# Weighting two key tiles back to back, with values of 17 columns a head

### Which function is being tuned?

```python
h = layernorm(x) * (1 + ca) + sa
q, k, v = split(h @ w_qkv.T + b_qkv)             # 16 heads of 16
scores = einsum('bhqd,bhkd->bhqk', q, k) / sqrt(16) + causal
out = einsum('bhqk,bhkd->bhqd', softmax(scores), v)
x = x + ga * (out @ w_out.T + b_out)
x = x + gb * experts(layernorm(x) * (1 + cb) + sb)
```

### Which lines change?

Weightings are kept back until two tiles are formed, and then follow each other in TensorE's queue. `probs` gets four slots where it had three, and ScalarE waits for a slot accordingly. The values of a head take 17 columns in `v_sb`, without the zeros; the rows of bank 6 that are thus no longer written are zeroed once by VectorE. The planner's own times for a weighting change too.

```diff
+VW = HD + 1
+BURST, SWITCH_TIME = 2, 230
...
-            if weigh is not None:
-                fill(weigh[3])
-                plan.append(("weigh", weigh[0], weigh[1]))
-                tensor(HG * weigh[2] * 234 / QB, weigh[3])
-                if weigh[0] < n:
+            if len(weigh) == BURST:
+                fill(weigh[-1][3])
+                tensor(SWITCH_TIME, weigh[0][3])
+                for of_n, of_kt, of_width, formed in weigh:
+                    plan.append(("weigh", of_n, of_kt))
+                    tensor(HG * of_width * 216 / QB, formed)
+                if weigh[0][0] < n:
                     plan.append(("heads_out", n - 1))
                     scalar = max(scalar, now + TO_READER) + 480
-            weigh = (n, kt, width, scalar + TO_WRITER + (MASK_TIME if kt >= b * TB else 0))
+                weigh = []
+            weigh.append((n, kt, width, scalar + TO_WRITER + (MASK_TIME if kt >= b * TB else 0)))
...
-        v_sb = sb1("v_sb", [P, NT, H, CT], F32)
-        probs = sb1("probs", [P, 3, HG, QB], F32)
+        v_sb = sb1("v_sb", [P, NT, H, VW], F32)
+        probs = sb1("probs", [P, PR, HG, QB], F32)
...
-            link(pool.memset(v_sb[:, :, :, :], 0.0))
-            pool.memset(v_sb[:, :, :, HD:HD + 1], 1.0).then_inc(v_zeroed, 1)
+            pool.memset(v_sb[:, :, :, HD:VW], 1.0).then_inc(v_ones, 1)
...
-                    if h == 0 and s >= 3:
-                        act.wait_ge(weighted, s - 2)
-                    act.activation(probs[:, s % 3, h, 0:width], of_ring(*ev)[:, 0:width], ACT.Exp)\
+                    if h == 0 and s >= PR:
+                        act.wait_ge(weighted, s - PR + 1)
+                    act.activation(probs[:, s % PR, h, 0:width], of_ring(*ev)[:, 0:width], ACT.Exp)\
...
+                if not first:
+
+                    dve.wait_ge(mods_read, 3)
+                    dve.memset(bank[VALUE_BANK][:, :], 0.0).then_inc(value_bank_zeroed, 1)
...
-                    mm = pe.matmul(bank[VALUE_BANK][CT * h:CT * (h + 1), lo:QB], v_sb[:, kt, g * HG + h, :],
-                                   probs[:, s % 3, h, 0:QB - lo], start=first, stop=last,
+                    mm = pe.matmul(bank[VALUE_BANK][CT * h:CT * h + VW, lo:QB], v_sb[:, kt, g * HG + h, :],
+                                   probs[:, s % PR, h, 0:QB - lo], start=first, stop=last,
                                    skip_group_check=True)
```

More of the change, by code:

```diff
@@ L233, in project @@
                 parts_at[split[0]] = now + SPLIT_TIME
-    weigh = None
+    weigh = []
     beside = [ev for k in range(TAIL_TILES + TAIL_LAG + 1) for ev in tail_slot(k, 0, TAIL_TILES)]
@@ L274, in attention_plan @@
                     ring.append(vector[-1])
-            if weigh is not None:
-                fill(weigh[3])
-                plan.append(("weigh", weigh[0], weigh[1]))
-                tensor(HG * weigh[2] * 234 / QB, weigh[3])
-                if weigh[0] < n:
+            if len(weigh) == BURST:
[5 more added lines that the diff above has]
+                if weigh[0][0] < n:
                     plan.append(("heads_out", n - 1))
                     scalar = max(scalar, now + TO_READER) + 480
-            weigh = (n, kt, width, scalar + TO_WRITER + (MASK_TIME if kt >= b * TB else 0))
+                weigh = []
+            weigh.append((n, kt, width, scalar + TO_WRITER + (MASK_TIME if kt >= b * TB else 0)))
             project()
     plan += beside
-    plan.append(("weigh", weigh[0], weigh[1]))
-    plan.append(("heads_out", weigh[0]))
-    plan.append(("turn_heads", weigh[0]))
+    plan += [("weigh", n, kt) for n, kt, width, formed in weigh]
+    plan.append(("heads_out", weigh[0][0]))
+    plan.append(("turn_heads", weigh[0][0]))
     for k in range(TAIL_TILES, NT + TAIL_LAG + 1):
@@ L389, in sb1 @@
             return attention.enter_context(nc.sbuf_tensor(name, shape, dt))
+        PR = BURST + 2
         stacks = sb1("stacks", [P, 2, 2, HG, S], BF16)
         hT = sb1("hT", [P, DT, S], F32)
-        v_sb = sb1("v_sb", [P, NT, H, CT], F32)
-        probs = sb1("probs", [P, 3, HG, QB], F32)
+        v_sb = sb1("v_sb", [P, NT, H, VW], F32)
+        probs = sb1("probs", [P, PR, HG, QB], F32)
         early = probs[:, :, :, :].rearrange("p a b c -> p (a b c)")
@@ L447, in layer @@
         pool_chain = sem("pool_chain")
-        v_zeroed = sem("v_zeroed")
+        v_ones = sem("v_ones")
+        value_bank_zeroed = sem("value_bank_zeroed")
         c_exp = sem("c_exp")
@@ L765, in _ @@
                         pool.wait_ge(ring_read_a, exps(n, kt))
-                        d = probs[:, s % 3, :, 0:P]
+                        d = probs[:, s % PR, :, 0:P]
                         pool.affine_select(out=d, in_=d, compare_op=ALU.is_ge, fill=0.0, base=0,
@@ L1011, in values @@
                 if b == 0:
-                    dve.wait_ge(v_zeroed, 1)
+                    dve.wait_ge(v_ones, 1)
                     dve.wait_ge(mods_read, 2)
@@ L1310, in weigh_values @@
                 first, last = kt == key_tiles(n % NB)[0], kt == key_tiles(n % NB)[-1]
+                if first and n == 0:
+                    pe.wait_ge(value_bank_zeroed, 1)
                 if first and n >= 1:
```

### Where does the old version spend its time?

How to read it: one execution, slowest core, us unless ns; L and a number is a source line. 1 busy time by engine, 2 the same in 40 slices (tenths; PEclk the granted TensorE clock), 3 DMA queues, 4 the chain that set the end, 5 groups by cost and what they waited for, 6 DMA issues and landing times.

```text
span 752.1 us, 12244 instructions
## 1 busy us (share of the span) xinstructions
PE 670.8 (89%) x4290; PEld 370.7 (49%) x4290; DVE 547.9 (73%) x1431; ACT 454.9 (60%) x962; POOL 156.5 (21%) x230
## 2 busy tenths in 40 slices
PE   4686889899999999999999999998995189999994
PEld 3565544353333443333333333343634089999994
DVE  6753778898988986888898899963635457777762
ACT  1423446467777766776778777767782256666651
POOL 6000223132211233114322303110105201211122
PEclk9969779799999999999999999999998579999997
DMA  7326224633007033006800005000105464565100
GB/s 252 99 70 167 40 54 105 161 85 71 1 1 169 1 85 85 2 1 159 291 1 2 1 24 201 1 27 2 57 2 197 138 171 140 199 197 190 50 23 19
DMA packets 42112, 66.54 MB, mean 88 GB/s; under 512 B 3822, under 2 KB 31985, under 8 KB 41466
## 3 DMA queue, kind: packets, MB, share of 16 engines
q1 hardware_dynamic: 39746, 59.44, 28.5%
q0 software_dynamic: 2304, 6.31, 2.3%
HBM read 39.36 MB, written 26.78 MB: 88 GB/s over the span
## 4 chain that ended last, share of the span: by engine, by line
PE 75%; DVE 9%; ACT 6%; issue 4%; DMA 2%; POOL 2%; SPq 1%; DVEq 0%; POOLq 0%; ACTq 0%
PE bank L1316 17%; PE bank L1366 15%; PE bank L1394 14%; PE bank L1500 9%; PE bank L1483 8%; PE bank L1261 4%; ACT probs L872 3%; PE bank L1419 1%; PE bank L1466 1%; DVE chunk_max L1119 1%; DVE masked L1125 1%; PE bank L1443 1%; PE bank L1290 1%; PE bank L1299 1%; ACT qk_sb L822 1%
## 5 line engine op out<-in xcount | busy, mean ns | idle before, releaser
L872 ACT ACTIVATE probs<-bank 128x512 f32<-128x512 f32 (+3 forms) x640 | 294.5, 541 | 91.1 <-PE bank L1394 89.6
L1119 DVE TENSOR_REDUCE chunk_max<-bank 128x1 f32<-128x512 f32 x384 | 251.2, 685 | 34.4 <-PE bank L1366 32.9
L1366 PE MATMUL bank<-stacks 96*128 96x512 bf16 (+3 forms) x640 | 197.4, 362 | 4.1 <-DVE chunk_max L1125 2.1
L1394 PE MATMUL bank<-stacks 104*128 104x512 bf16 (+3 forms) x640 | 186.4, 353 | 6.0 <-ACT probs L872 2.1
L1316 PE MATMUL bank<-probs,v_sb 128*32 128x512 f32 (+3 forms) x1280 | 151.9, 547 | 1.8 <-POOL probs L767 1.7
L1125 DVE CUSTOM_DVE_ANT_0 masked<-bank,causal 128x128 bf16<-128x128 f32 (+3 forms) x256 | 120.6, 484 | 19.9 <-PE bank L1366 19.2
L1366 PEld LDWEIGHTS bank<-stacks 96*128 96x128 bf16 x640 | 55.0, 98 | 145.7 <-DVE chunk_max L1119 78.4
L767 POOL TENSOR_SCALAR_AFFINE_SELECT probs<-probs 128x512 f32<-128x512 f32 x64 | 40.6, 634 | 303.9 <-ACT probs L872 303.7
L1394 PEld LDWEIGHTS bank<-stacks 104*128 104x128 bf16 x640 | 62.0, 100 | 72.8 <-ACT probs L872 22.4
L1500 PE MATMUL bank<-w_split,acts 128*128 128x256 f32 x576 | 79.2, 283 | 0.0
L1500 PEld LDWEIGHTS bank<-w_split,acts 128*128 128x128 f32 x576 | 73.8, 189 | 1.5 <-issue 0.7
(11 more groups left out here) (143 smaller groups left out, 542.5 us busy)
## 6 DMA issues: line engine op xcount, KB each, us to landing
stacks<-qk_rows SPq DMA_DIRECT2D x6, 1536.0 KB, 12.1
w_raw<-w_in SPq DMA_DIRECT2D x8, 1024.0 KB, 5.0
w_raw<-w_down SPq DMA_DIRECT2D x8, 1024.0 KB, 8.1
qk_rows<-part SPq DMA_DIRECT2D x32, 192.0 KB, 2.9
slot_rows<-empty SPq DMA_DIRECT2D x1, 5140.0 KB, 29.3
slots_sb<-slot_rows SPq DMA_DIRECT2D x8, 514.0 KB, 4.1
qk_rows<-part SPq DMA_DIRECT2D x32, 128.0 KB, 2.4
stacks<-qk_rows SPq DMA_DIRECT2D x8, 384.0 KB, 4.5
```

The source lines that it names most:

```text
L872: act.activation(probs[:, s % 3, h, 0:width], of_ring(*ev)[:, 0:width], ACT.Exp)\
L1119: dve.tensor_reduce(to, src[:, 0:QB], AX.X, ALU.max).then_inc(max_read, 1)
L1366: pe.matmul(bank[MAX_BANKS[u % 3]][:, 0:width], stack(g, 0)[0:KR, h, q0:q0 + P], stack(g, 1)[0:KR, h, c * QB:c * QB + width], start=True, ...
L1394: pe.matmul(of_ring(*ev)[:, 0:QB - lo], stack(g, 1)[0:KR + MR, h, kt * P:(kt + 1) * P], stack(g, 0)[0:KR + MR, h, b * QB + lo:(b + 1) * QB ...
```

### How long did it take before?

| What | Value |
|---|---|
| median of 3 runs | 754.14 us (751.66 to 759.69) |
| the profiled execution's own span | 752.1 us |
| TensorE (PE) busy | 670.8 us, 89% |
| VectorE (DVE) busy | 547.9 us, 73% |
| ScalarE (ACT) busy | 454.9 us, 60% |
| GpSimd (POOL) busy | 156.5 us, 21% |
| weighting (L1316), 1280 records | 151.9 us busy on PE |
| weighting's share of the chain that ended last | 17% |
| first and last weighting record | 87.5 and 563.7 us |
| memset of `v_sb` on POOL (L711), once | 6.9 us |

### What happened to the run time?

New time over old: 1.0491, so slower.

The kernel became slower: 791.79 us (median of 4 runs, 787.2 to 793.38) against 754.64 us for the kernel before (median of 4 runs), a ratio of 1.0491 with a 95% interval of 1.0457 to 1.0524. That is 37 us more; the prediction was 741 us.

What follows compares the result with a forecast made beforehand. The prediction took TensorE to set the time where the change acts: 80 pairs at 0.22 us save 18 us, less 5 us not kept, giving about 741 us, in a range of 733 to 751 us.

Steps and rivals of the forecast that it cites:

- TensorE sets the time in the middle of the attention: Mid-attention: TensorE busy 99.19 and 99.27 us of two 100 us stretches, VectorE 87 to 89 us, ScalarE 73 us.
- A pair saves 0.22 us of TensorE's queue, 18 us over 80 pairs: TensorE's queue: two weightings hold it 2.18 us, a pair 1958 ns by the planner's constants; 160 tiles, so 80 pairs.
- The memset and the zeroed bank are small: The 6.9 us memset runs early on GpSimd, away from the chain of waits; zeroing one bank costs VectorE under 1 us.
- A microsecond off TensorE's queue is one off the end, less 5 us for VectorE: Mid-attention savings reach the end if VectorE and ScalarE keep up; 5 us off for VectorE's banks and TensorE's not-full first 100 us.
- The strongest way to the other side: Burst starves VectorE, maxima fall behind, TensorE's queue waits 0.3 us at 80 pairs: about 760 us; slower by over 1%: 0.07.

### Why was the prediction wrong?

The forecast was 741 us, 13 us under the kernel before; the kernel took 791.79 us, 37 us over it. The main cause: two weightings in a row keep TensorE from filling VectorE's three banks for 1.9 us, VectorE runs dry, and it can't take in the rest of the period what it missed. With the new layout and the order of events held as it was, pairs alone took the kernel from 750.35 to 780.61 us; with VectorE's reductions of full tiles cut to half their columns, the same pairs cost 8.5 us instead of 30.3 us. The second cause is the order that the planner in the kernel writes for pairs. It costs 27 us when the weightings are taken apart again (777.7 us for 750.35 us in the old order). The costs overlap, and the kernel with both takes 791.79 us.

In the kernel as changed the two can't be told apart by its waits. TensorE waited 18.1 us in total for VectorE to free a bank with pairs in the old order, but only 5.7 us here. Its planner puts a maximum in only where it reckons a bank to be free, so the maxima come later in the order instead, and most of the delay (about 33 us more than before) stands ahead of the scores.

Step by step:

- *TensorE sets the time in the middle of the attention.* Right for the kernel before: with weightings one at a time, cutting VectorE's full-tile maxima to half their columns moved the time only from 750.35 to 748.08 us.
- *A pair saves 0.22 us of TensorE's queue, 18 us over 80 pairs.* Right: a full pair held the queue for 1.93 us where two single weightings held it for 2.18 us, and with pairs in the old order all weightings together took about 17 us less. The Trainium skill, TensorEngine Tiling (Array Packing), section Key Properties, says that a change of the tiling mode drains the engine, while a change of tile within a mode does not. The trace is in line with that: one change in and one out saved gave 0.25 us.
- *The memset and the zeroed bank are small.* Right: the new layout with single weightings took 750.35 us, 0.4% under the kernel before.
- *A microsecond off TensorE's queue is one off the end, less 5 us for VectorE.* This step failed. It read VectorE's 87 to 89 us in 100 as if the free time could be used at any moment. But VectorE works only on what lies in its banks. Its idle time ahead of the maxima grew from 54 to 101 us, and its busy share in the middle fell to 78 us in 100 instead of rising to 90. With pairs in the unchanged order the maxima came about 33 us later in all and the scores about 7 us (counted from the start of one TensorE record to the start of the next, beyond the usual spacing): in place of the 5 us taken off, some 40 us, against the 17 us that the weightings saved.
- *The strongest way to the other side: a wait of 0.3 us at each pair, 24 us against 18 us saved, about 760 us.* The right mechanism, sized too small, and all outcomes slower by over 1% were given 7%. The maxima alone came 33 us later, where it had 24 us of waits. The delay of the scores and the new order were not in it.
- *What was left out: the order.* The diff changes the planner, and the prediction didn't ask what order would come out. The planner places a maximum only when, by its own reckoning, one of the three banks is free. With pairs it therefore placed fewer maxima for each key tile: 592 of 640 stood ahead of block 14's scores, for 617 before. This is not from its new charges: computed again with the charge for the switch at zero, the planner gives 592 as well; with single weightings and the new charges it gives 631. The maxima then fall due at block starts (TensorE stood for 2.24 and 2.50 us ahead of the last block), and the output projection, which waits until all maxima are emitted, began at 542.4 us instead of 495.5 us, when the block before the last was over. The last two blocks took 7 us more than before. The larger loss stands early: blocks 1 and 2 (of 0 to 15) took 94.7 us for 80.8 us, and still 90.3 us in the new order with the weightings apart.

The Trainium skill, Perfetto Trace Analysis, section Optimization Strategy, says that the same gap coming again and again on the engine that should be full can mean too little SBUF or PSUM for the next tile. The trace agrees: the gaps of up to 0.7 us in front of the maxima, 65 of them with pairs in the old order and 11 with singles, end when VectorE frees a bank.

What stays open: the 8.5 us that pairs still cost with a lighter VectorE. The trace of that run points to the scores, whose banks ScalarE empties: counted from start to start, the delay ahead of them grew by about 15 us over the singles with lighter maxima, that ahead of the maxima by about 8 us, and TensorE's listed waits for ScalarE rose from 2.0 to 6.1 us. Halving the exponentials from the fourth block on, with the whole maxima, gave 8.8 us back (780.61 to 771.8 us). But that was not run with single weightings, and both engines were not made lighter at once, so ScalarE's part is not shown. What in the new order delays blocks 1 and 2, and what the late block starts and the late projection cost, was not run apart either.

### What carries over to other kernels?

Before work on a shared engine is batched, compare the length of the batch with what the engines it feeds have buffered, at the mean time of one piece from the rows: here 1.9 us of pair against three banks of 0.48 to 0.69 us each, which at a pair read from the trace were empty 1.1 us after it began, on an engine that needed nearly nine tenths of its time. In this kernel a mean busy share under 100% was no reserve, as the work in the banks ran out before the batch did. And where a planner or scheduler is fed the new costs, compare the order that it writes before counting on the old one: how far ahead does the work run that other work waits for?

### What was not expected of the hardware?

The granted clock also fell where TensorE had stood. In the kernel after, in stretches of 10 us around the wait ahead of the last block (columns: the stretch, busy us of PE, PEld, DVE, ACT and POOL, PEclk):

```profile
528.00:538.00 10.00, 8.21 (x42) 2.50 (x40) 8.94 (x18) 6.09 (x12) 0.00 (x0) 1.00 0.00 1
538.00:548.00 10.00, 6.31 (x32) 3.11 (x32) 1.45 (x6) 3.78 (x8) 2.52 (x4) 0.66 0.01 2
548.00:558.00 10.00, 9.08 (x57) 5.39 (x54) 5.35 (x22) 6.10 (x15) 0.64 (x1) 1.00 0.15 52
```

TensorE stood for 2.24 us up to 539.09 and for 2.50 us up to 541.98. The clock was 0.66 on the mean of the stretch that holds the second wait: part of it went at 1.2 GHz instead of 2.4 GHz. Over the whole execution it was 0.912, for 0.936 before. So a wait can cost more than its own length.

What this is worth of the 37 us can be bounded, as an estimate from the clock of the stretches: the share not granted, times the length. After, the clock was 0.85 from 88 to 188 us, 0.97, 0.98 and 0.97 in the next three stretches of 100 us, 0.96 to 565 us and 0.95 to 605 us, which makes 28 us. Before, it was 0.90 from 88 to 188 us, 0.98 in the third stretch and 1.00 in the others to 565 us, which makes 12 us. So in the attention the slower clock took no more than some 16 us directly, and less where TensorE had no work. With pairs in the old order, which cost 30 us, the mean clock was no lower than with singles (0.935 and 0.933).
